# Attention outputs in a fused attention and mixture-of-experts kernel: PSUM emptied by a ScalarE copy, division on GpSimd

## The diff under test

VectorE's part of an output (`take_out`) goes. ScalarE copies the 9 used columns of each of 16 blocks of 32 (144 columns in all) from `MISC` to `outs`, which has two buffers, and so waits for the addition of two outputs earlier. GpSimd raises the sums to the power -1, multiplies, and adds the input as before. A constant `neg_one` is set at the start. `link` makes the engine wait for its own instruction.

```diff
+        neg_one = sb("neg_one", [P, T, 4], F32)
...
+        outs = sb("outs", [P, 2, T, 4, Dh + 1], F32)
...
                 pool.wait_ge(misc_free, misc_no["out", b, g] + 1)
                 cols_g = slice(32 * g, 32 * g + 32)
+                link(pool.tensor_tensor(rden[:, g % 2, :, :], outs[:, g % 2, :, :, Dh], neg_one[:, :, :], ALU.pow))
+                link(pool.tensor_tensor(att[:, :, cols_g].rearrange("p t (j d) -> p t j d", d=Dh), outs[:, g % 2, :, :, 0:Dh],
+                                        rden[:, g % 2, :, :].unsqueeze(3).broadcast_to([P, T, 4, Dh]), ALU.mult))
                 pool.tensor_tensor(x1[:, b, :, cols_g], xt[:, b % 3, :, cols_g], att[:, :, cols_g], ALU.add).then_inc(x1_done, 1)
...
+            pool.memset(neg_one[:, :, :], -1.0)
...
+            def take_out(b, g):
+
+                act.wait_ge(misc_full, misc_no["out", b, g] + 1)
+                if G * b + g >= 2:
+                    act.wait_ge(x1_done, G * b + g - 1)
+                act.activation(outs[:, g % 2, :, :, :], MISC[:, :].rearrange("p (t j r) -> p t j r", t=T, r=32)[:, :, :, 0:Dh + 1],
+                               ACT.Copy).then_inc(misc_free, 1)
...
             def empty_misc(job):
 
+                if job[0] == "out":
+                    take_out(job[1], job[2])
...
-            def take_out(b, g):
-
-                dve.wait_ge(misc_full, misc_no["out", b, g] + 1)
-                ot = MISC[:, :].rearrange("p (t j r) -> p t j r", t=T, r=32)
-                link(dve.reciprocal(rden[:, g % 2, :, :], ot[:, :, :, 8]))
-                cols_g = slice(32 * g, 32 * g + 32)
-                dve.tensor_tensor(att[:, :, cols_g].rearrange("p t (j d) -> p t j d", d=Dh),
-                                  ot[:, :, :, 0:8],
-                                  rden[:, g % 2, :, :].unsqueeze(3).broadcast_to([P, T, 4, Dh]),
-                                  ALU.mult).then_inc(misc_free, 1)
...
-                if job[0] == "out":
-                    take_out(job[1], job[2])
```

## The program it belongs to

```python
# attention, on the layer norm of x
q = (x @ Wq + bq).reshape(B, N, H, Dh).transpose(0, 2, 1, 3)
k = (x @ Wk + bk).reshape(B, N, H, Dh).transpose(0, 2, 1, 3)
v = k
attn = softmax(einsum('bhnd,bhmd->bhnm', q, k) * C ** -0.5)
out = einsum('bhnm,bhmd->bhnd', attn, v).transpose(0, 2, 1, 3).reshape(B, N, C)

# the whole
x = x + attention(layernorm(x))
x = x + experts(layernorm(x))      # top 2 of 8, exact gelu, weighted sum
```

## The kernel as it stood

| | before |
|---|---|
| time, median of 3 (lowest to highest) | 365.57 us (365.27 to 366.27) |
| the profiled execution's own time; its span | 367.61 us; 365.6 us |
| TensorE matmul busy | 308.3 us (84%) |
| VectorE busy | 258.1 us (71%) |
| ScalarE busy | 223.7 us (61%) |
| GpSimd busy | 165.7 us (45%) |
| chain that ended last, by engine | TensorE 45%, VectorE 31%, issue 8%, ScalarE 7%, GpSimd 3%, DMA 3% |
| granted TensorE clock, mean | 0.947 |

### Its profile

How to read it: one execution, slowest core, us unless ns; L and a number is a source line. 1 busy time by engine, 2 the same in 40 slices (tenths; PEclk the granted TensorE clock), 3 DMA queues, 4 the chain that set the end, 5 groups by cost and what they waited for, 6 DMA issues and landing times.

```text
span 365.6 us, 7484 instructions
## 1 busy us (share of the span) xinstructions
PE 308.3 (84%) x2513; PEld 158.6 (43%) x2513; DVE 258.1 (71%) x650; ACT 223.7 (61%) x293; POOL 165.7 (45%) x218
## 2 busy tenths in 40 slices
PE   7987888998999899999897888885699999999700
PEld 3421222232333233233221222224599999999600
DVE  5687798878897998998999987732349444448204
ACT  1416767999876887677786676793246555555300
POOL 4997228311089002782003650027504777764640
PEclk9996999999999999999999999999579999999955
DMA  4979700110100110100110160004135777797114
GB/s 123 340 201 190 117 2 2 31 29 0 30 2 2 29 31 11 50 1 2 29 31 15 46 204 30 2 7 141 58 97 160 249 233 255 234 306 255 45 52 156
DMA packets 32840, 34.68 MB, mean 95 GB/s; under 512 B 3098, under 2 KB 23618, under 8 KB 32804
## 3 DMA queue, kind: packets, MB, share of 16 engines
q1 hardware_dynamic: 30308, 29.06, 28.2%
q0 software_dynamic: 2496, 5.15, 4.3%
HBM read 10.69 MB, written 9.25 MB: 55 GB/s over the span
## 4 chain that ended last, share of the span: by engine, by line
PE 45%; DVE 31%; issue 8%; ACT 7%; DMA 3%; POOL 3%; POOLq 1%; SPq 0%; DVEq 0%; ACTq 0%
DVE q_aug L867 20%; PE ST L1339 11%; PE AV L1267 8%; PE SM L1217 8%; ACT probs L774 4%; PE ST L1321 3%; PE ST L1323 3%; PE ST L1322 2%; DVE q_aug L874 2%; PE ST L1253 2%; DMA bqk<-L_attn_bk 2%; DVE stats L821 2%; PE MISC L1239 1%; POOL xs L562 1%; PE MISC L1298 1%
## 5 line engine op out<-in xcount | busy, mean ns | idle before, releaser
L867 DVE TENSOR_REDUCE q_aug<-SM 128x1 f16<-128x512 f32 x240 | 152.9, 686 | 24.4 <-PE SM L1217 22.8
L774 ACT ACTIVATE probs<-ST 128x1024 f32<-128x1024 f32 x128 | 124.7, 1025 | 42.7 <-PE ST L1253 42.6
L1217 PE MATMUL SM<-kTm,qT 128*128 128x512 f16 x240 | 81.6, 390 | 13.4 <-DVE q_aug L867 12.1
L1267 PE MATMUL AV<-probs,v_aug 128*32 128x512 f32 x512 | 69.1, 612 | 0.9 <-ACT probs L774 0.5
L562 POOL DMA_INDIRECT xs<-x2s,pos x32 | 31.8, 994 | 71.6 <-DVE pos L980 63.1
L1019 DVE TENSOR_TENSOR w<-ST,wblk 128x512 f32<-128x512 f32 x46 | 31.7, 690 | 40.1 <-PE ST L1323 37.5
L1217 PEld LDWEIGHTS SM<-kTm,qT 128*128 128x128 f16 x240 | 20.7, 98 | 83.7 <-DVE q_aug L867 79.0
L690 ACT ACTIVATE w<-w 128x512 f32<-128x512 f32 x46 | 29.0, 630 | 44.9 <-DVE w L1019 42.7
L572 POOL DMA_INDIRECT yt<-w,dest x46 | 44.7, 973 | 19.9 <-issue 13.4
L1339 PE MATMUL ST<-w 128*128 x368 | 52.7, 288 | 0.0
L1339 PEld LDWEIGHTS ST<-w 128*128 128x128 f32 x368 | 46.4, 198 | 0.1
(11 more groups left out here) (176 smaller groups left out, 376.5 us busy)
## 6 DMA issues: line engine op xcount, KB each, us to landing
wblk<-wpk SPq DMA_DIRECT2D x46, 258.0 KB, 2.6
xg<-xs SPq DMA_DIRECT2D x10, 260.0 KB
xs<-xg SPq DMA_DIRECT2D x4, 520.0 KB, 9.8
w<-L_ffn_W SPq DMA_DIRECT2D x1, 2048.0 KB, 11.2
kTm<-kT SPq DMA_DIRECT2D x32, 64.0 KB, 2.0
probs<-yt SPq DMA_DIRECT2D x4, 512.0 KB, 4.5
xt<-L_attn_x SPq DMA_DIRECT2D x4, 256.0 KB, 6.7
out<-x SPq DMA_DIRECT2D x4, 256.0 KB, 3.1
```

Of the source, the lines that this page charges most:

```text
L774: act.activation(probs[:, n % 4, :, :], ST[:, n % 2, :, :], ACT.Exp, scale=SCALE).then_inc(exp_done, 1)
L867: dve.tensor_reduce(q_aug[:, b % 2, m % 4, m // 4, 24:25], SM[m % 2][:, :], AX.X, ALU.max, negate=True).then_inc(sm_max, 1)
L1217: pe.matmul(SM[m % 2][:, :], qT0[:, b % 2, h // 4, P * (m % 4):P * (m % 4) + P], kTm[:, b % 2, h // 4, h % 4, :], start=True, stop=True).t ...
L1267: last = pe.matmul(AV[32 * j:32 * j + 32, :], v_aug[:, b % 2, c, 4 * g + j, :], probs[:, (2 * u + j // 2) % 4, j % 2, :], start=(c == 0), ...
```

## On the chip

Slower: a run takes 5.0% more time than it did.

| | before | after |
|---|---|---|
| time, median (lowest to highest) | 365.42 us (365.12 to 366.27) | 385.35 us (380.68 to 387.26) |
| profiled execution's own time; span | 367.61 us; 365.6 us | 380.68 us; 378.7 us |
| VectorE busy; GpSimd busy | 258.1 us; 165.7 us | 251.1 us; 219.0 us |

The ratio is 1.0499, 95% interval 1.04 to 1.0597: about 20 us slower.

A forecast was written before the change was run, and what follows sets the result against it. The prediction took VectorE's row maxima together with TensorE's in-order stream as the bound in the last three images; 3 x 7.2 + 1 + 1 - 3 = +20.6 us gave 385 us, with a range of 373 to 397 us.

The forecast's parts named there:

- the fallen clock: TensorE's clock falling in the new stalls; named only together with a 3.5 us power, for 395 us or more.
- The power: 3.0 us: GpSimd's power over 16 columns at each output: 1.05 us if mostly fixed, 3.5 if growing with columns; 3.0 taken.
- One output on GpSimd costs 3.6 us more: At each output GpSimd adds 3.0 us for the power, 0.45 for the multiplication and 0.2 for waits.
- 7.2 us at each of three ends, hardly hidden: Ends of the last three images: two outputs back to back behind eight scatters, VectorE's statistics waiting; 7.2 us each.
- About 1 us at the first image's end: At the end of the first image the longer GpSimd outputs add about 1 us.
- 3 us back from VectorE, 1 us spent on ScalarE's copies: VectorE loses 0.54 us at 16 outputs, at most 6 us back, 3 counted; copies cost 1 us in the first image.
- The case of 374 us: Power at 1.05 us, all fixed: 365.6 + 3 x 3.4 + 1 - 3 = 374 us.
- the main sum: Whole kernel: 3 x 7.2 + 1 + 1 - 3 = +20.6 us, a little less if inner stalls are partly hidden: 385 us.
- the case of 395 us: Power at 3.5 us, in proportion to columns, and TensorE's clock falling in the new stalls: 395 us or more.
- The rival of a faster kernel: Power 1 us, inner images have slack, VectorE's full 6 us return against 3.4 at the end: 364 us; chance 0.05.

## Looking back

### Why the prediction was right, and which terms of it were wrong

385 us was predicted and 385.35 us measured. The main cause was named rightly: the power on GpSimd, 2.92 us over 16 columns, stands twice behind eight scatters at the ends of the last three images, and VectorE's statistics, and then the row maxima and TensorE, wait for it in order. With the power alone replaced by a subtraction of 0.22 us the kernel took 365.02 us, against 385.35 us. That the sum met the number so closely is partly luck; two of its terms, what comes back from VectorE and the fallen clock, were wrong by 3 to 4 us each in opposite directions. In the traces the stretch in which outputs are taken grew by 17.7 us; the rest of the 20 us between the medians lies elsewhere, and its cause is open.

- The power: 3.0 us, put between a fixed 1.05 us and 3.5 us in proportion to the columns. Measured 2.92 us. Right.
- One output on GpSimd costs 3.6 us more: two outputs took 7.86 us where two additions took 0.87, so 3.5 us each. Right.
- 7.2 us at each of three ends, hardly hidden: from the first scatter to the statistics it took 18.08, 17.95 and 17.94 us instead of 11.46, 11.77 and 10.98, so 6.6, 6.2 and 7.0 us more. Right within 1 us each, 19.8 instead of 21.6 us in sum. The place matters: with the third output moved ahead of the scatters the kernel took 376.6 us. The last image lost 2.5 us by it, as the scatters then waited behind a third output that came late.
- About 1 us at the first image's end: VectorE waited 0.61 us there. Right.
- 3 us back from VectorE, 1 us spent on ScalarE's copies, so 2 us net: mis-sized. With the division left out altogether, VectorE's relief and the copies together gave 6.2 us (359.72 against 365.9 us). The count took only instructions, 0.54 us an output. It passed over a wait: in the last image VectorE stood 3.31 us before a division until TensorE's transposes came, and the placing of tokens, which the scatters need, stood behind it. With only that division moved behind the placing, the kernel before took 362.1 instead of 367.24 us, and its scatters started 4.08 us earlier, 3.8 us of it by the move. The copies took 0.3 us each as estimated, but their 1 us does not show: without the division it took 63.25 us from TensorE's transposes ahead of the first output to the first image's statistics, and 63.21 us in the kernel before.
- The case of 374 us left out the 1 us at the first image's end that the main sum has; with it the case is 375 us. In the case of 395 us a power of 3.5 us gives some 389 to 390 us, and the rest is a clock term that was not worked out.
- The fallen clock stood only in the case of 395 us and not in the sum: missing term. Behind a stall of 6.5 us the granted clock was 0.50, the lower level, and eight value matmuls took 1.93 instead of 1.07 us. With the stall filled by matmuls of no use the next statistics came 1.5 us earlier in the third image. The Trainium skill, "TensorE: Matmul & The Clock Gate", section "HAM oscillation — how this bites in real kernels", describes a kernel in which waits for DMA leave TensorE idle and each next stretch begins at the lower clock. The trace here agrees, with a wait for VectorE: 6.53 us of idle time, then a granted clock of 0.50.

The runs, one step at a time: -6.2 us for VectorE's relief and the copies (no division at all, 359.72 us); +5.3 us for two short linked GpSimd instructions an output, a subtraction in the power's place and the multiplication (365.02 us); then the power (385.35 us). Of the 5.3 us, the traces put 3.6 us at the three ends, between the first scatter and the statistics, and 1.0 us ahead of the first output, where the two kernels are the same. Of the power's 20 us, 3 x 5.4 = 16.1 us are the instructions themselves at three ends, and 2 x 1.5 = 3.0 us more come in the two images that start behind a stall. For the first of these two the filled stall shows that it is the clock; for the second the filling didn't hold the clock, and it is inferred from the same 1.5 us and the same rows. The last 1 us of the 20 is open.

The rival of a faster kernel needed the power at 1 us; with an instruction of 0.22 us in its place and the full relief of VectorE, the kernel came out level with the one before (ratio 0.996, interval 0.991 to 1.0011). Even then nothing is won, since two outputs are still 1.6 us longer on GpSimd behind each row of scatters.

### What to carry to other kernels

Before work moves to an engine that is 45% busy, look at what stands ahead of it in that engine's list and at who waits behind it in order: here 3.5 us an output cost nothing that the traces show at nine outputs (from the first image's statistics to the first scatter it took 42.36 us with the power and 42.37 us without), and nearly in full where two of them followed eight scatters. When work leaves an engine, count the waits that leave with it as well as its busy time; one 3.31 us wait, with its 0.54 us of instructions, gave back about 4 us, and the other fifteen pairs of 0.54 us, 8 us of busy time, about 2 us. An operation that a trace shows at one size (1.05 us over 4 columns) is bracketed at another by "all fixed" and "all in proportion", and the sum is done for both.

### What the runs showed of the hardware

- The power on GpSimd took 1.05 us over 4 columns and 2.92 us over 16. An estimate from these two sizes is 0.156 us a column and some 0.43 us fixed. A subtraction of the same 16 columns took 0.22 us. A reciprocal of the same 16 columns took VectorE 0.25 us, and the multiplication 0.29 us there against 0.41 us on GpSimd. The Trainium skill, "GPSIMD Engine Reference", section "4.1 Engine selection", sends elementwise work on a tile to VectorE and calls GpSimd about 2 times slower with two inputs; here it was 1.4 times for the multiplication. The power took 12 times as long as the reciprocal, which is another operation with one input.
- The granted clock's return behind the long idle stretch of the tail varied between executions of nearly the same work: from layer norm's transposes to the end it took 103.0 and 103.4 us in two executions of the kernel after and 106.6 us in the kernel whose inner stalls TensorE filled with matmuls of no use. In stretches of 4 us the granted clock was 1.00 again from 280 us on in the first, from 284 us in the second and from 288 us in the third, with the transposes at 275.68, 277.76 and 275.50 us. Another 1.5 us arose in the first 37 us, before any output was taken: in the stretch from 32 to 36 us the granted clock was 1.00 in one execution of the kernel after and 0.57 in the other. Together that is of the size of the range of the kernel after, 380.68 to 387.61 us over two comparisons; but both traces are of its quicker executions, so the share of each is open.
- 24 matmuls in a stall held the clock in one image, where 1.0 us of idle time followed, and not in the next, where 1.64 us followed. With the third output ahead of the scatters TensorE stood idle 3.21 us in the fourth image, and the clock fell there too: value matmuls of 1.94 us. With the power left out it stood idle 1.11 us in the third image, and they took 1.06 us.
